# The fp8 weight rounding shared out anew between ScalarE, VectorE and GpSimd in a two-layer transformer kernel

**Trace summary.** The page is one execution under the profiler, slowest core; times in us unless marked ns, Lnnn a source line. Parts: engine busy times, 40 slices in busy tenths (PEclk is TensorE's granted clock), DMA queues, the critical chain, the costliest instruction groups (busy, mean ns, idle before and its releaser), DMA issues.

```text
span 105.2 us, 1863 instructions; the slowest of 8 cores (103.6 to 105.2 us)
## 1 busy us (share of the span) xinstructions
PE 69.6 (66%) x486; PEld 38.7 (37%) x486; DVE 78.3 (74%) x156; ACT 54.1 (51%) x96; POOL 58.7 (56%) x87
## 2 busy tenths in 40 slices
PE   3929976999796995940498924850399047579740
PEld 1308744353374733310134402410234027457320
DVE  0303426886899989824889879996999995899961
ACT  0792669964796999269856222235034026224110
POOL 6403100000095989997799899355873995996000
PEclk9999998555555579997559999587559985557995
DMA  1999999999990000000000000000000000000002
GB/s 28 183 235 281 305 327 364 321 308 288 295 380 19 0 0 3 0 0 0 0 0 0 9 0 0 0 0 0 0 0 0 0 0 0 0 9 0 3 0 100
DMA packets 2604, 9.10 MB, mean 86 GB/s; under 512 B 417, under 2 KB 1314, under 8 KB 1954
## 3 DMA queue, kind: packets, MB, share of 16 engines
q1 hardware_dynamic: 2160, 8.78, 27.2%
q10 hardware_dynamic: 434, 0.20, 0.7%
HBM read 8.72 MB, written 0.26 MB: 85 GB/s over the span
## 4 chain that ended last, share of the span: by engine, by line
DVE 24%; PE 23%; issue 20%; POOL 13%; ACT 10%; DMA 6%; DVEq 1%; SPq 1%; POOLq 1%; ACTq 0%
DMA ctxT<-in_ctxT 6%; PE bank L490 3%; DVE b_hq L1156 3%; PE bank L520 3%; PE bank L679 3%; DVE late L1212 3%; POOL w L317 3%; PE bank L551 3%; DVE late L1176 2%; DVE q L1091 2%; PE bank L527 2%; DVE soft L1055 2%; ACT raw L835 2%; PE bank L464 2%; PE bank L556 2%
## 5 line engine op out<-in xcount | busy, mean ns | idle before, releaser
L457 PE MATMUL bank<-zeros 128*128 128x512 bf16 x70 | 22.2, 465 | 1.8 <-POOL eps L269 1.8
L457 PEld LDWEIGHTS bank<-zeros 128*128 128x128 bf16 x70 | 7.9, 117 | 11.4 <-issue 8.0
L297 POOL TENSOR_TENSOR x_all<-x_all,tail 128x256 f32<-128x256 f32 x2 | 1.7, 831 | 18.3 <-DMA tail<-in_w_tail 18.3
L311 POOL TENSOR_TENSOR raw<-raw,q 128x512 f32<-128x512 f32 x8 | 11.1, 1402 | 1.3 <-DVE q L1096 1.3
L317 POOL TENSOR_TENSOR w<-raw,q 128x512 bf16<-128x512 f32 x8 | 9.9, 1255 | 0.0
L679 PE MATMUL bank<-d_xT,w 128*128 128x128 fp8e4 x64 | 6.9, 298 | 1.5 <-ACT d_xT L894 1.5
L1055 DVE TENSOR_TENSOR soft<-soft 128x512 f16<-128x512 f32 x8 | 6.7, 855 | 1.0 <-ACT soft L815 1.0
L679 PEld LDWEIGHTS bank<-d_xT,w 128*128 128x128 bf16 x64 | 6.4, 140 | 2.1 <-issue 2.0
L835 ACT ACTIVATE raw<-raw,winv 128x1024 f32<-128x1024 f32 x6 | 6.7, 1148 | 0.7 <-DVE winv L1078 0.7
L815 ACT ACTIVATE soft<-bank,pad_col 128x512 f32<-128x512 f32 x8 | 5.2, 682 | 2.7 <-PE bank L556 2.7
L996 DVE BATCH_NORM_STATS2 a_st<-x_all 128x6 f32<-128x256 f32 x2 | 0.9, 426 | 7.5 <-DMA x_all<-in_x 7.5
(11 more groups left out here) (161 smaller groups left out, 186.9 us busy)
## 6 DMA issues: line engine op xcount, KB each, us to landing
raw<-in_w_gating SPq DMA_DIRECT2D x1, 2048.0 KB, 21.4
raw<-in_w_gate SPq DMA_DIRECT2D x1, 1024.0 KB, 10.7
raw<-in_w_up SPq DMA_DIRECT2D x1, 1024.0 KB, 12.9
raw<-in_w_down SPq DMA_DIRECT2D x1, 1024.0 KB, 15.6
raw<-in_w_linear SPq DMA_DIRECT2D x1, 1024.0 KB, 23.9
lnw<-in_ln_w SPq DMA_DIRECT2D x1, 512.0 KB, 24.5
tail<-in_w_tail SPq DMA_DIRECT2D x1, 386.0 KB, 22.2
cb<-in_consts_b SPq DMA_DIRECT2D x1, 384.0 KB, 8.0
```

Of the source, the lines that this page charges most:

```text
L311: G.tensor_tensor(raw8[:, w, part], raw8[:, w, part], magic[w][:, part], ALU.add).then_inc(E["w_add"], 1)
L457: mm(bank[at][:], zeros[:, 0:P], zeros[:], start=True, stop=True)
```

**Old kernel.**

- time before, median of 3: 106.77 us (106.34 to 107.51)
- profiled execution: 106.78 us
- its span, slowest core: 105.2 us (cores 103.6 to 105.2)
- busy: TensorE: 69.6 us, 66%
- busy: VectorE: 78.3 us, 74%
- busy: ScalarE: 54.1 us, 51%
- busy: GpSimd: 58.7 us, 56%

**Computes.**

```python
x = x + xattn(layernorm(x), ctx, ctx, mask, w_q, w_k, w_v, w_o, b_o)   # 32 heads of 8, causal softmax
# ternary layer: activations rounded to int8 by row, weights to -1, 0, 1 by their mean magnitude
h = silu(bit_linear(layernorm(x), w_gate)) * bit_linear(layernorm(x), w_up)     # 256 -> 1024
x = x + bit_linear(rms_norm(h, ln_weight), w_down)                              # 1024 -> 256
x = x + wkv(w, u, layernorm(x), ctx)                                            # y, and its state by exp and max
# fp8 layer: both operands of each product rounded to float8_e4m3fn
a = gelu(qdot(layernorm(x), w_gating[0])) * qdot(layernorm(x), w_gating[1])     # 256 -> 1024
x = x + qdot(a, w_linear)                                                       # 1024 -> 256
```

**Change tried.** The gating weight is loaded as two halves of 1 MB: the first ahead of the ternary weights, the second behind the tail weights. The mask of the exponent bits on VectorE is replaced by a pass of ScalarE (`w_magnify`: the magnitude times 2^20, written as bf16) and one `max` on VectorE; GpSimd now subtracts the constant and then adds it back. The constant is the whole scaled magnitude now, where it was a power of two. The first half's pass stands ahead of the attention's exponentials on ScalarE, with its GpSimd work right behind it; the sums of the third ternary weight and the rounding of the first move behind them. The second half's pass stands behind the first tile's SiLU and squares, the third weight's behind the second tile's squares. The biases and the decays on GpSimd move behind the first half's four take-offs; two take-offs of the second half move ahead of the variance of block c. The scales for the SiLU and the mean square (`b_scales`, `b_rms_scale`) move from GpSimd to VectorE. ScalarE's function tables for SiLU, the exponential of block c and the GELU are loaded by small activations ahead of their first use. The magnitudes of the ternary sums go to `tern` instead of `w8`.

```diff
         half = sb("half", [P, TILES])
-        unread = sb("unread", [P, 4])
+        unread = sb("unread", [P, 6])
         eps = sb("eps", [P, TILES])
...
         w8 = sb("w8", [P, 3, HC * D], BF16)
-        w_abs = w8[:, 0, :]
         woT = tail[:, T_WO:T_BO].rearrange("p (e m) -> p e m", e=2)
...
-        names = """ld_id ld_spread ld_x0 ld_x1 ld_kv ld_q ld_ctx ld_cb ld_mask ld_g ld_u ld_d ld_tail ld_lnw ld_g8 ld_l8 stored
-            p_set p_decay m_pad m_set w_abs w_sum w_scale w_inv w_rnd w_tern w_and w_mag w_add w_8
+        names = """ld_id ld_spread ld_x0 ld_x1 ld_kv ld_q ld_ctx ld_cb ld_mask ld_g ld_u ld_d ld_tail ld_lnw ld_g8 ld_u8 ld_l8 stored
+            p_set p_decay m_pad m_set w_abs w_sum w_scale w_inv w_rnd w_tern w_big w_mag w_add w_8
             a_bn a_aggr a_ve a_rstd a_xh a_xT a_xTe a_xb a_kv a_kh a_kl a_vh a_v a_pl a_kT a_kTe a_q a_qh a_ql a_qT a_qTe
...
             sp.dma_start(cb[:, B_M2:B_ALL], consts_b[:, B_M2:B_ALL]).then_inc(E["ld_spread"], 16)
+            sp.dma_start(raw8[:, 0, :], w_gating[:, 0:HC * D]).then_inc(E["ld_g8"], 16)
             sp.dma_start(raw[:, 0, :], w_gate).then_inc(E["ld_g"], 16)
...
             sp.dma_start(raw[:, 2, :], w_down).then_inc(E["ld_d"], 16)
-            sp.dma_start(raw8[:, 0:2, :].rearrange("p a n -> p (a n)"), w_gating).then_inc(E["ld_g8"], 16)
             sp.dma_start(tail[:], w_tail).then_inc(E["ld_tail"], 16)
+            sp.dma_start(raw8[:, 1, :], w_gating[:, HC * D:2 * HC * D]).then_inc(E["ld_u8"], 16)
             sp.dma_start(raw8[:, 2, :], w_linear).then_inc(E["ld_l8"], 16)
...
                 part = slice(h * 512, (h + 1) * 512)
-                G.tensor_tensor(raw8[:, w, part], raw8[:, w, part], magic[w][:, part], ALU.add).then_inc(E["w_add"], 1)
+                G.tensor_tensor(raw8[:, w, part], raw8[:, w, part], magic[w][:, part], ALU.subtract).then_inc(E["w_add"], 1)
...
                 part = slice(h * 512, (h + 1) * 512)
-                G.tensor_tensor(w8[:, w, part], raw8[:, w, part], magic[w][:, part], ALU.subtract).then_inc(E["w_8"], 1)
-
-            def b_scales(t):
-                pool.wait_ge(E["b_dq"], t + 1)
-                pool.wait_ge(E["w_scale"], 2)
-                G.tensor_tensor(bs[:, t, 4:6], bs[:, t, 1:2].broadcast_to([P, 2]), wsq[:, 0:2], ALU.mult).then_inc(E["b_cu"], 1)
-
-            def b_rms_scale(t):
-
-                pool.wait_ge(E["b_cu"], t + 1)
-                G.tensor_scalar(bs[:, t, 17:18], bs[:, t, 5:6], bs[:, t, 5:6], 1.0 / HID, ALU.mult, ALU.mult).then_inc(E["b_c2"], 1)
+                G.tensor_tensor(w8[:, w, part], raw8[:, w, part], magic[w][:, part], ALU.add).then_inc(E["w_8"], 1)
...
             root(1, "a")
-            a_bias(0)
-            decays()
-            a_bias(1)
             w_put_on(0, 0)
             w_put_on(0, 1)
-            variance(0, "b")
-            root(0, "b")
             w_put_on(0, 2)
...
             w_take_off(0, 2)
-            b_scales(0)
+            w_take_off(0, 3)
+            a_bias(0)
+            decays()
+            a_bias(1)
+            variance(0, "b")
+            root(0, "b")
             variance(1, "b")
             root(1, "b")
-            w_take_off(0, 3)
-            b_scales(1)
-            b_rms_scale(0)
             b_weigh(0)
             b_mean_square(0, 0)
-            b_rms_scale(1)
             b_mean_square(0, 1)
...
             b_down_scale(1)
+            w_take_off(1, 0)
+            w_take_off(1, 1)
             variance(0, "c")
             root(0, "c")
-            w_take_off(1, 0)
-            w_take_off(1, 1)
             w_take_off(1, 2)
+            w_take_off(1, 3)
+            w_put_on(2, 0)
             c_key_exponent(0)
-            w_put_on(2, 0)
+            w_put_on(2, 1)
             c_value_in(0)
...
             c_values(0)
-            w_take_off(1, 3)
+            w_put_on(2, 2)
             c_key_exponent(1)
...
             c_values(1)
-            w_put_on(2, 1)
-            w_put_on(2, 2)
+            w_put_on(2, 3)
             variance(1, "d")
             root(1, "d")
-            w_put_on(2, 3)
             w_take_off(2, 0)
...
             a_turn_maxima(1)
-            w_add_rows()
             a_scores_by_key(1, 0)
...
             a_weigh_values(0, 1)
+            w_add_rows()
             a_weigh_values(0, 2)
...
                 act.wait_ge(E[loaded], 16)
-                if w:
-                    act.wait_ge(E["w_abs"], w)
-                A.activation(w_abs, raw[:, w, :], ACT.Abs, accum_out=asum[:, w:w + 1]).then_inc(E["w_abs"], 1)
+                A.activation(tern[:, w, :], raw[:, w, :], ACT.Abs, accum_out=asum[:, w:w + 1]).then_inc(E["w_abs"], 1)
...
                 A.activation(w_half(tern, w, h), w_half(w_rnd, w, h), ACT.Sign, bias=-ROUND).then_inc(E["w_tern"], 1)
+
+            def w_magnify(w):
+                act.wait_ge(E[("ld_g8", "ld_u8", "ld_l8")[w]], 16)
+
+                if w == 0:
+                    act.wait_ge(E["a_qT"], TILES)
+                elif w == 1:
+                    act.wait_ge(E["a_pv"], TILES)
+                else:
+                    act.wait_ge(E["w_8"], W_PARTS)
+                A.activation(magic[w], raw8[:, w, :], ACT.Abs, scale=2.0 ** 20).then_inc(E["w_big"], 1)
...
             a_take_queries_turned(0)
+            w_magnify(0)
             w_add_columns(0, "ld_g")
             w_add_columns(1, "ld_u")
-            w_add_columns(2, "ld_d")
             a_exp(0, 0)
...
             a_exp(0, 3)
-            w_round(0, 0)
-            w_round(0, 1)
+            w_add_columns(2, "ld_d")
             a_exp(1, 0)
...
             a_exp(1, 3)
+            w_round(0, 0)
+            w_round(0, 1)
             w_round(1, 0)
...
             b_take(0)
+            load_table(1, ACT.Silu)
             b_silu(0, 0)
...
             b_silu(0, 1)
-            load_table(1, ACT.Silu)
             b_squares(0, 0)
             b_squares(0, 1)
+            w_magnify(1)
             b_take(1)
...
             b_squares(1, 1)
+            load_table(4, ACT.Exp)
+            w_magnify(2)
             b_take_hidden(1, 0)
...
             c_past_now(1)
+            load_table(5, ACT.Gelu_apprx_tanh)
             d_take(0)
...
-            def w_powers(w):
-
-                dve.wait_ge(E["ld_g8" if w < 2 else "ld_l8"], 16)
-
-                if w == 0:
-                    dve.wait_ge(E["a_qT"], TILES)
-                elif w == 1:
-                    dve.wait_ge(E["a_pv"], TILES)
-                else:
-                    dve.wait_ge(E["w_8"], W_PARTS)
-                V.tensor_scalar(magic[w].bitcast(U16), raw8[:, w, :].bitcast(U16).rearrange("p (n two) -> p n two", two=2)[:, :, 1],
-                                0x7F80, None, ALU.bitwise_and).then_inc(E["w_and"], 1)
-
             def w_constants(w):
-                dve.wait_ge(E["w_and"], w + 1)
-                V.tensor_scalar(magic[w], magic[w], 2.0 ** -6, 1.5 * 2.0 ** 20, ALU.max, ALU.mult).then_inc(E["w_mag"], 1)
+                dve.wait_ge(E["w_big"], w + 1)
+                V.tensor_scalar(magic[w], magic[w], 1.5 * 2.0 ** 14, None, ALU.max).then_inc(E["w_mag"], 1)
...
                 V.tensor_scalar(bs[:, t, 1:2], bs[:, t, 0:1], ln_rs["b"][:, t:t + 1], QUANT_EPS, ALU.mult, ALU.max).then_inc(E["b_dq"], 1)
+
+            def b_scales(t):
+                dve.wait_ge(E["b_dq"], t + 1)
+                dve.wait_ge(E["w_scale"], 2)
+                V.tensor_scalar(bs[:, t, 4:6], wsq[:, 0:2], bs[:, t, 1:2], None, ALU.mult).then_inc(E["b_cu"], 1)
+
+            def b_rms_scale(t):
+                dve.wait_ge(E["b_cu"], t + 1)
+                V.tensor_scalar(bs[:, t, 17:18], bs[:, t, 5:6], bs[:, t, 5:6], 1.0 / HID, ALU.mult, ALU.mult).then_inc(E["b_c2"], 1)
...
             a_maxima(0, 3)
+            w_constants(0)
             a_maxima(1, 0)
...
             a_low(0, 1)
-            w_means()
             a_low(0, 2)
             a_low(0, 3)
-            w_powers(0)
+            w_means()
             a_inverse_sums(0)
...
             a_low(1, 1)
-            w_constants(0)
             a_low(1, 2)
...
             b_inverse_scale(0)
-            w_powers(1)
             b_factor(0)
             b_integers(0)
+            b_scales(0)
+            b_rms_scale(0)
             a_sum(1)
             statistics(1, "b", "a_x1")
-            w_constants(1)
             mean_and_variance(1, "b")
...
             b_integers(1)
+            b_scales(1)
+            b_rms_scale(1)
             b_weigh(0)
...
             b_hidden_scale(0)
+            w_constants(1)
             b_hidden_inverse(0)
...
             b_hidden_integers(1, 1)
-            w_powers(2)
+            w_constants(2)
             c_exponents(0)
-            w_constants(2)
             c_carry_exponent(0)
```

**Effect.** The kernel now needs 2.2% more time.

| | before | changed |
|---|---|---|
| median | 106.96 us (106.34 to 107.51) | 109.25 us (108.5 to 110.0) |
| ratio of the runs | 1 | 1.0215, 95% interval 1.0121 to 1.0309 |
| profiled execution, its span | 106.78 us, 105.2 us | 110.0 us, 108.5 us |
| spans over the cores | 103.6 to 105.2 us | 104.9 to 108.5 us |

The time lies above the forecast range of 103.8 to 107.0 us. Two things are seen in the spans. Every core is slower, and the slowest core lies further from the middle of the eight than it did (median core 105.7 us in this execution, slowest 108.5 us).

The account below looks back on a forecast made before the run. The prediction took a relay of small waits as the bound, VectorE busiest (74% of the span) and no engine saturated. 106.77 less 1.0 (recurrence stage) and 0.3 (after it) gave about 105.5 us, range 103.8 to 107.0.

Parts of the forecast that it names:

- the taking of tile 0's turned rows: ScalarE before the first SiLU: one more pass of 1.95 us, some 0.9 absorbed by waits, moves it from 42.30 to about 43.4.
- the SiLU would no longer wait for GpSimd's scales and its table: First SiLU on ScalarE: without the 3.09 us idle and then the table load, it starts near 45.2 instead of 47.06 us.
- the second pass, ahead of tile 1's taking, would eat its length: ScalarE's second new pass, 1.95 us, uses up the SiLU's gain of about 1.8 us.
- The sum up to the gated product: All steps up to tile 1's gated product on VectorE, staying near 53.74 us: net 0, within 0.7 us.
- the normalised rows of the recurrence would come 2.4 us later: Recurrence stage: GpSimd does two take-offs, 2.4 us, ahead of the variance; the first scan comes about 1 us later.
- the stage would still win 1.0 us: Recurrence stage: masking of 2.17 us gone from VectorE, table load off the path, less contention; net 1.0 us gained.
- The table load of 1.28 us: Recurrence stage, ScalarE: the exponential's table load at 70.09 us leaves the path, part of the net 1.0 us gain.
- contention a little less: Recurrence stage: contention with GpSimd is a little less, within the net 1.0 us gain; no size of its own.
- 0.3 us would come behind it: After the recurrence stage: 0.3 us gained from fewer GpSimd operations ahead of the last layer normalisation.
- The way to a slower kernel that the forecast priced at 108.2 us: Tile 1's pass costs 1.95 us with smaller gain before it, delayed variance unrepaid; slower by over 1% had chance 0.14.

**Why the prediction was wrong.**

The main cause: the change puts GpSimd's rounding of the first half of the gating weight beside VectorE's subtractions of the rounded probabilities in the attention stage. VectorE's subtraction of two SBUF tiles of 128x512 takes 0.67 us alone and 1.3 to 1.4 us there; the four of tile 0 took 5.5 us instead of 2.65, which is more than the mask of 1.77 us that the change takes from VectorE in the same stretch, and TensorE waited for them before it made the last scores. From the first subtraction to the end of the last exponential it took 10.47 us instead of 8.51 on the median core. With GpSimd's work of that stage moved behind seven of the subtractions, and with a second cost taken out that lay hidden under it (VectorE's wait of 1.35 us for a sum that ScalarE now makes later), the stretch was 8.67 us and the kernel took 1.0028 times the time of the kernel before, against 1.0215 for the change as it is. That is the time of the kernel before and not the gain that was forecast (a ratio of 0.988): the other costs and gains of the change, below, about balance. The other way round, the kernel before with five needless GpSimd additions in this window and no other edit took 1.0279 times its time, with 10.79 us in that stretch.

Taking the contention from the first four subtractions alone gave 9.78 us and a ratio of 1.0154: the wait for the sum then stood open, and the fifth subtraction met GpSimd. The two costs overlap, and their shares of the 1.8 us are not separate numbers; no run took out the wait for the sum alone.

The Trainium skill, "SBUF — State Buffer", section "Who interferes with whom", says that a VectorE instruction with two SBUF inputs contends with a GpSimd instruction that reads SBUF, and that one with at most one SBUF input, outside the two-port modes, does not. For these two kinds the traces agree: the subtractions (two SBUF inputs) went from 0.67 to over 1.2 us beside GpSimd, and the row maxima (one PSUM input) kept 0.62 us. A scaling of a 128x3 tile, with one SBUF input, was slowed too, from 0.14 to 0.77 us; in which mode it ran, no run here shows.

Step by step:

- That the taking of tile 0's turned rows would move by about 1.1 us, from 42.3 to 43.4 us: wrong, and this is the step that failed. It moved by 3.0 us on the median core (41.53 to 44.49) and 4.3 us on the slowest (42.30 to 46.62). The forecast counted the new pass and the free time on ScalarE, and held everything else of the attention stage for unchanged. That GpSimd's rounding now starts 12 us earlier (22.30 us and not 34.23), and which VectorE work it then runs beside, was not asked. The part behind the exponentials went from 8.45 to 10.08 us. By ScalarE's timeline that is the rounding of the first ternary weight, moved there: on the slowest core four passes of 128x1024 in a row, 4.26 us, stand where two stood, 2.19 us, and ScalarE has no gap up to the taking. No run put this rounding back.
- That the SiLU would no longer wait for GpSimd's scales and its table: right. It follows the taking by 1.79 us instead of 4.54, a gain of 2.75 us. But it was to start 1.8 us earlier than before and started 0.2 us later, since the taking had slipped.
- That the second pass, ahead of tile 1's taking, would eat its length: right up to there, and of little worth behind it. The stretch from the first SiLU to the gated product of tile 1 grew by 1.6 us. With the pass cut to 64 columns that stretch shrank by 1.0 us, but the next one grew, so that tile 0's normalisation in block c came 1.0 us earlier on the three cores with a low clock and not at all on the other five; the time was 1.0108 times that of the kernel before. The sum up to the gated product was forecast as 0 and was 1.8 us on the median core (52.74 to 54.56).
- That the normalised rows of the recurrence would come 2.4 us later: right, 2.3 us. That the stage would still win 1.0 us: wrong. Over both normalisations it took 21.34 us and not 21.07. The table load of 1.28 us had not been worth its length, since VectorE had stood only 0.69 us for that exponential; and beside GpSimd a product of 128x256 (forecast: contention a little less) took 1.37 us instead of 0.41. Putting the variance back in its place alone gave 0.35 us over the two stretches.
- That 0.3 us would come behind it: 1.0 us came behind the second normalisation (27.78 to 26.80 us). From tile 1's gated product to the end, 1.3 us were forecast and 0.7 us came (48.85 to 48.14 us, sums of the medians).
- The way to a slower kernel that the forecast priced at 108.2 us, the second pass at its full length and a delayed variance that is not repaid, came near the measured 109.25 us by luck: cutting the pass gained nothing on five cores, the variance was repaid but for 0.35 us, and the 1.96 us of the attention stretch were not in it.

The time is that of the slowest of eight cores. In the two profiled executions the median core's span grew by 0.9 us (104.8 to 105.7), the slowest one's by 3.3 us (105.2 to 108.5). But that execution of the kernel before had a high median core: over the 23 executions of it that the experiments' ratios rest on, the median core's span is 104.1 us on average and the slowest core lies 0.9 us above it (0.4 to 1.8). Over the four executions of the changed kernel it is 105.8 us, and the slowest lies 2.0 us above it (1.3 to 2.8). So by these about 1.7 us of the loss are on the median core and about 1.1 us are spread. Part of the spread is the clock (last section); why the first stage also spreads more, 23.55 to 26.07 us to the first subtraction against 23.95 to 25.65 before, was not settled.

**What to carry to other kernels.**

Before work is moved to an idle stretch of GpSimd, list what VectorE does there: here the operations with two SBUF inputs on its path cost twice as much (1.3 to 1.4 us and not 0.67). Two waits that end at the same place hide each other, so an experiment that takes away one should look in the trace for what ends the wait next before it calls the first one cheap. And with a shortened wait of 2.75 us in hand, check what stands ahead of it on the same engine: here it was taken up by the 3.0 us by which the work ahead of it came later.

**What was not expected of the hardware.**

On three of the eight cores of the changed kernel the eight matmuls of tile 1's up product ran at the granted clock of 0.50 (1.2 GHz) to their end, and so did the four matmuls on zeros behind them; TensorE had stood 2.44 us before. The timeline of TensorE, the slowest core and then core 3:

```profile
54.68 3.57 PE L606 MATMUL bank<-tern,b_qT 128*128 128x512 bf16 x8 [2.44 <-ACT b_qT L839]
58.05 1.91 PE L443 MATMUL bank<-zeros 128*128 128x512 bf16 x4
```

```profile
52.58 3.32 PE L606 MATMUL bank<-tern,b_qT 128*128 128x512 bf16 x8 [2.44 <-ACT b_qT L839]
55.74 1.03 PE L443 MATMUL bank<-zeros 128*128 128x512 bf16 x4
```

Busy time by stretch, slowest core and core 3; the seventh field is the granted clock:

```profile
58.10:59.90 1.80, 1.80 (x7) 0.68 (x6) 1.80 (x2) 0.69 (x3) 1.80 (x2) 0.50 0.00 0
```

```profile
55.70:56.80 1.10, 1.10 (x9) 0.59 (x7) 1.10 (x2) 1.00 (x3) 1.10 (x1) 1.00 0.00 0
```

The matmuls on zeros, there to hold the clock, stand ahead of the turning of the hidden integers: at the low clock they took 1.91 us and not 1.03, and the stretch to the next normalisation was 11.74 us on these three cores and 10.7 to 11.1 us on the others. In the kernel before this stretch varied by 0.6 us (8.57 to 9.15).

The low clock itself is not new. In the kernel before, the same four matmuls on zeros took 1.7 to 1.9 us on four of the eight cores; but from the taking to tile 1's normalisation in block c it took 32.2 to 32.5 us on all eight, so nothing was left of it. In the changed kernel the same distance is 31.1 us on five cores and 32.1 us on the three with the low clock. So one late rise of the clock turns matmuls that were meant to help into part of the path, on some cores and not on others, and takes most of the 1.2 us that the change gains in these stages.
